# A macaron layer on one core: router logits in column groups, a reordered transition, softplus with its bias in the product

## The edit

The router's logits come from four column groups of TensorE, with the weights stationary (padded to 32 columns) and one group per sequence; ScalarE copies them and TensorE turns them back into token rows. In both blocks they are made for all sequences at once. The bias `b_dt` becomes a row of `w_dt`, against a row of ones that the projection's copy adds. The softplus is max(z, 0) + ln(1 + w) - ((1 + w) - 1 - w) with w = exp(-|z|), where the last terms now go through `dt_sb` by operations with two ALU steps. D's product moves from slot 3 to slot 6 of a sequence, and several pieces of the transition between the first experts and the scan change places.

```diff
             def route(r):
                 act.wait_ge(rt_top, r + 1)
                 nc.scalar.activation(score[:, 0], top[:], ACT.Exp, scale=-1.0).then_inc(rt_exp, 1)
@@ -480,25 +493,27 @@
                 if b > 0:
                     act.wait_ge(c_rows, 16 * b)
                     act.wait_ge(pj_bt, b)
-                nc.scalar.activation(proj, pj_bank(b, 0)[0:R + 2 * N, :], ACT.Copy).then_inc(pj_copy, 1)
+                nc.scalar.activation(proj, pj_bank(b, 0), ACT.Identity, bias=ident[:, R:R + 1]).then_inc(pj_copy, 1)
 
             def project_abs(b, k):
                 act.wait_ge(pj_z, KC * b + k + 1)
                 if b > 0:
-                    act.wait_ge(pj_rest, KC * b)
-                nc.scalar.activation(w_exp[:, k], pj_bank(b, k), ACT.Abs, bias=b_sb[:, k:k + 1]).then_inc(pj_abs, 1)
-                nc.scalar.activation(dt_sb[:, k, seq(b)], pj_bank(b, k), ACT.Relu, bias=b_sb[:, k:k + 1]).then_inc(pj_max, 1)
-
-            def project_exp(b):
-                act.wait_ge(pj_abs, KC * (b + 1))
-                nc.scalar.activation(w_exp[:], w_exp[:], ACT.Exp, scale=-1.0).then_inc(pj_exp, 1)
+                    act.wait_ge(pj_rest, KC * (b - 1) + k + 1)
+                nc.scalar.activation(w_exp[:, k], pj_bank(b, k), ACT.Abs).then_inc(pj_abs, 1)
+                act.wait_ge(pj_abs, KC * b + k + 1)
+                nc.scalar.activation(w_exp[:, k], w_exp[:, k], ACT.Exp, scale=-1.0).then_inc(pj_exp, 1)
+
+            def project_u(b, k):
+                act.wait_ge(pj_exp, KC * b + k + 1)
+                nc.scalar.activation(dt_sb[:, k, seq(b)], w_exp[:, k], ACT.Copy, bias=1.0).then_inc(pj_u, 1)
 
             def project_ln(b):
 
-                act.wait_ge(pj_exp, b + 1)
+                act.wait_ge(pj_exp, KC * (b + 1))
                 if b > 0:
-                    act.wait_ge(pj_sum, KC * b)
-                nc.scalar.activation(log_w, w_exp[:], ACT.Ln, bias=1.0).then_inc(pj_ln, 1)
+                    act.wait_ge(pj_dt, KC * b)
+                for k in (range(KC) if b == 0 else (slice(0, KC),)):
+                    nc.scalar.activation(log_w[:, k], w_exp[:, k], ACT.Ln, bias=1.0).then_inc(pj_ln, 1)
 
             def decay(s):
                 if s >= RING:
@@ -536,12 +551,11 @@
                         ln_copy(1, 7)
                     if more and b != 1 and n == 0:
                         project_copy(b + 1)
-                    late = int(b == 0)
-                    if more and n in (1 + late, 2 + late):
-                        project_abs(b + 1, n - 1 - late)
-                    if more and n == 3 + late:
-                        project_exp(b + 1)
-                    if more and n == 4 + late:
+                    for k in range(KC):
+                        if more and n == ((1, 5), (2, 5))[b == 0][k]:
+                            project_abs(b + 1, k)
+                            project_u(b + 1, k)
+                    if more and n == 6:
                         project_ln(b + 1)
                     if b == 0 and n == 14:
                         project_copy(2)
...
                 ln_copies(0, b)
+                if b >= 2:
+                    shared_tanh(0, 0, b - 2)
+            route_copy(0)
             route(0)
-            for b in range(2):
-                for fo in range(KC):
-                    shared_tanh(0, b, fo)
+            for fo in range(KC):
+                shared_tanh(0, 1, fo)
             routed(0)
             act.wait_ge(a_log_in, 16)
             nc.scalar.activation(a_exp[:], a_in[:], ACT.Exp).then_inc(a_ready, 1)
...
             ln_copies(1, 0)
+            act.wait_ge(consts, 1)
             project_copy(0)
             for k in range(KC):
                 project_abs(0, k)
-            project_exp(0)
             project_ln(0)
-            for fo in range(KC):
-                shared_tanh(0, 3, fo)
-            ln_copies(1, 1)
+            shared_tanh(0, 3, 1)
             act.wait_ge(a_ready, 2)
-            ahead(0)
-            ln_copy(1, 4)
+            act.wait_ge(pj_dt, KC)
+            decay(0)
+            ln_copy(1, 2)
+            outer(0)
+            ln_copy(1, 3)
             for s in range(1, AHEAD):
                 ahead(s)
-            ln_copy(1, 5)
+            for q in (4, 5):
+                ln_copy(1, q)
             for b in range(BATCH):
                 scan(b)
             for fo in range(KC):
                 shared_tanh(1, 0, fo)
             shared_tanh(1, 1, 0)
             ln_copies(2, BATCH - 1)
+            route_copy(1)
             route(1)
...
@@ -620,22 +640,25 @@
                 for q in range(2 * b, 2 * b + 2):
                     ln_transposes(c, q)
 
-            def route(r, b):
-                c = 2 * r
-                if r == 1:
-                    pe.wait_ge(sc_dve, states_by("dve", min(N * (BATCH - 1) + (ROUTES + (N,))[b] + 3, STATES)))
-                pe.wait_ge(ln_xnT, (GT // 2) * c + 2 * b + 2)
-                for i in range(LT * b, LT * (b + 1)):
-                    for k in range(KC):
-                        last = nc.tensor.matmul(LG[r][:, i, :], xnT[:, k, i * P:(i + 1) * P], w_rt[:, k, :],
+            def route(r):
+                pe.wait_ge(ln_xnT, (GT // 2) * (2 * r + 1))
+                for k in range(KC):
+                    for b in range(BATCH):
+                        last = nc.tensor.matmul(LG_T[32 * b:32 * (b + 1), :], w_rt[:, k, :], xnT[:, k, b * L:(b + 1) * L],
                                                 start=(k == 0), stop=(k == KC - 1))
+                last.then_inc(rt_lg, 1)
+
+            def route_turn(r):
+                pe.wait_ge(rt_lgc, r + 1)
+                for i in range(LT):
+                    last = nc.tensor.transpose(Y[:, i * P:(i + 1) * P], lg_sb[:, i * P:(i + 1) * P], ident[:])
                 last.then_inc(rt_logits, 1)
 
...
-            def shared_gate_up(r, b, fo):
+            def shared_gate_up(r, b, fo, halves=(0, 1)):
+                if (r, b, fo) == (0, 1, 1):
+                    pe.wait_ge(rt_read, 1)
                 if (r, b, fo) == (0, 3, 1):
                     pe.wait_ge(sh_x, 6)
                 elif (r, b) == (1, 0):
                     pe.wait_ge(sc_h, STATES - 1 + fo)
                 elif b > 0:
                     pe.wait_ge(sh_hidden, 2 * (BATCH * r + b - 1) + fo + 1)
-                if (r, b) == (0, 2):
+                if (r, b, fo) == (0, 2, 0):
+                    pe.wait_ge(ff_hidden, NR)
+                elif (r, b, fo) == (0, 2, 1):
                     pe.wait_ge(ff_yc, NR)
-                if (r, b) == (0, 3):
-                    pe.wait_ge(ln_xnT, GT // 2 + 2)
-                else:
-                    pe.wait_ge(ln_xnT, (GT // 2) * 2 * r + 2 * b + 2)
-                for w, dst in zip((0, F), shared_banks(r, b, fo)):
+                pe.wait_ge(ln_xnT, (GT // 2) * 2 * r + 2 * b + 2)
+                for h in halves:
                     for k in range(KC):
-                        last = nc.tensor.matmul(dst, w_gu[:, k, SHARED, w + fo * P:w + (fo + 1) * P],
+                        last = nc.tensor.matmul(shared_banks(r, b, fo)[h], w_gu[:, k, SHARED, h * F + fo * P:h * F + (fo + 1) * P],
                                                 xnT[:, k, b * L:(b + 1) * L], start=(k == 0), stop=(k == KC - 1))
-                last.then_inc(sh_gu, 1)
+                if 1 in halves:
+                    last.then_inc(sh_gu, 1)
 
...
                     if s + 2 < STATES:
                         turn_dbx(s + 2)
                     if s == 0:
@@ -838,13 +859,13 @@
                         shared_gate_up(1, 0, 0)
                     if s > 0:
                         add(s - 1)
-                    late = int(b == 0)
-                    if more and n in (late, late + 1):
-                        project_z(b + 1, n - late)
-                    if n == 3:
+                    for k in range(KC):
+                        if more and n == ((0, 4), (1, 4))[b == 0][k]:
+                            project_z(b + 1, k)
+                    if n == 6:
                         skip(b)
-                    if more and n in (8, 10):
-                        turn_dt(b + 1, (n - 8) // 2)
+                    if more and n in (9, 11):
+                        turn_dt(b + 1, (n - 9) // 2)
                     turn = 12 if more else 9
                     if b > 0 and n in (turn, turn + 1):
                         ln_transposes(2, 2 * (b - 1) + n - turn)
...
-                    shared_gate_up(0, 0, 0)
-                if b > 0:
-                    route(0, b - 1)
-            route(0, BATCH - 1)
+                if b in (1, 2):
+                    shared_gate_up(0, 0, b - 1)
+            route(0)
+            route_turn(0)
+            shared_gate_up(0, 1, 0, (0,))
             count(0)
-            shared_gate_up(0, 0, 1)
-            shared_gate_up(0, 1, 0)
+            shared_gate_up(0, 1, 0, (1,))
             shared_down(0, 0)
+            shared_gate_up(0, 1, 1)
             sequence(0)
```

(112 more changed lines are left out.)

58 lines of the change are left out of this document (34 added, 24 removed).

## The computation

```python
x = x + 0.5 * ffn(layernorm(x))
x = x + mamba(layernorm(x))
x = x + 0.5 * ffn(layernorm(x))

def ffn(x):
    logits = x @ router_w                      # 8 experts, one chosen per token
    expert_idx = argmax(logits, -1)
    xs = x * sigmoid(max(logits, -1))[:, None]
    out = sum over e of where(expert_idx == e, (silu(xs @ gate_w[e]) * (xs @ up_w[e])) @ down_w[e], 0)
    return out + silu(x @ shared_gate_w) * (x @ shared_up_w) @ shared_down_w

def mamba(x):
    dt_x, Bm, Cm = split(x @ W_x.T, [64, 80])
    dt = softplus(dt_x @ W_dt.T + b_dt)
    dA = exp(dt * -exp(A_log));  dBx = dt * Bm * x
    h_t = dA_t * h_{t-1} + dBx_t;  y_t = sum over n of h_t * C_t
    return y + x * D
```

## The kernel as it stood

| | |
|---|---|
| time, median of 3 | 526.12 us (524.78 to 528.85) |
| profiled execution, its time | 522.0 us |
| its span | 520.3 us |
| TensorE matmul busy | 437.2 us (84%) |
| VectorE busy | 342.8 us (66%) |
| GpSimd busy | 292.7 us (56%) |
| ScalarE busy | 260.2 us (50%) |
| first recurrence starts | 167.08 us |
| last router's top starts | 395.91 us |

### Its profile

One profiled execution on the slowest core, in us unless ns is written; L12 is line 12 of the kernel. 1 busy time (PEld: TensorE's weight loads), 2 busy tenths in 40 slices (PEclk: granted clock), 3 DMA queues, 4 the chain that ended last, 5 costly groups with the idle time before them and its releaser, 6 DMA issues. The chain is left out here.

```text
span 520.3 us, 7177 instructions
## 1 busy us (share of the span) xinstructions
PE 437.2 (84%) x2264; PEld 306.6 (59%) x2264; DVE 342.8 (66%) x555; ACT 260.2 (50%) x499; POOL 292.7 (56%) x226
## 2 busy tenths in 40 slices
PE   5988899999786785498688868779999998799975
PEld 4745455555444565386677667669846564455543
DVE  5567233433479559989999899999965932233222
ACT  1200233332046599969999999978511112233221
POOL 4303266663233376897998699877910057364723
PEclk9879999999998899989799979989999999799979
DMA  8960127210510031132132212322202542222300
GB/s 286 386 213 24 31 65 233 64 49 29 161 60 3 0 122 66 42 103 83 60 103 84 97 60 91 103 79 82 82 1 76 169 134 75 69 71 85 89 21 28
DMA packets 35507, 47.82 MB, mean 92 GB/s; under 512 B 5386, under 2 KB 24654, under 8 KB 35472
## 3 DMA queue, kind: packets, MB, share of 16 engines
q1 hardware_dynamic: 30208, 36.82, 22.1%
q0 software_dynamic: 5264, 10.56, 6.9%
HBM read 37.35 MB, written 14.60 MB: 100 GB/s over the span
## 5 line engine op out<-in xcount | busy, mean ns | idle before, releaser
L406 POOL TENSOR_TENSOR gs<-hs,c_sb 128x1024 f32<-128x1024 f32 x63 | 148.4, 2372 | 46.7 <-DVE hs L1130 30.3
L1130 DVE TENSOR_TENSOR_SCAN hs<-da,bank 128x1024 f32<-128x1024 f32 x64 | 145.0, 2277 | 8.4 <-PE bank L794 8.3
L695 PE MATMUL bank<-w_gu,tt 128*128 x184 | 94.5, 637 | 14.2 <-ACT tt L465 13.4
L794 PE MATMUL bank<-ident,dbx_t 128*128 128x128 f32 x512 | 73.3, 289 | 35.3 <-DVE hs L1130 29.2
L794 PEld LDWEIGHTS bank<-ident,dbx_t 128*128 128x128 f32 x512 | 60.0, 148 | 50.0 <-DVE hs L1130 38.9
L507 ACT ACTIVATE da<-dt_sb,a_neg 128x511 f32<-128x511 f32 x128 | 85.0, 714 | 7.7 <-DVE hs L1130 7.6
L521 ACT ACTIVATE dbx_t<-dtx_t,h_sb 128x256 f32<-128x256 f32 x194 | 83.8, 498 | 1.5 <-PE bank L794 1.5
L1038 DVE SCALAR_TENSOR_TENSOR q_sb<-th,bank 128x256 f32<-128x256 f32 x46 | 19.4, 421 | 98.2 <-ACT th L460 78.9
L810 PE MATMUL bank<-ident,gs 128*128 128x128 f32 x504 | 70.9, 288 | 8.7 <-POOL gs L406 8.6
L460 ACT ACTIVATE th<-bank,da 128x256 f32<-128x256 f32 x46 | 21.8, 473 | 109.2 <-PE bank L695 96.9
L810 PEld LDWEIGHTS bank<-ident,gs 128*128 128x128 f32 x504 | 61.2, 149 | 11.1 <-POOL gs L406 10.1
(11 more groups left out here) (128 smaller groups left out, 528.2 us busy)
## 6 DMA issues: line engine op xcount, KB each, us to landing
c_sb<-c_dram SPq DMA_DIRECT2D x64, 256.0 KB, 3.1
rows<-xn_no SPq DMA_DIRECT2D x8, 516.0 KB, 5.3
rows<-xn_no SPq DMA_DIRECT2D x1, 2064.0 KB
x_sb<-in_x SPq DMA_DIRECT2D x4, 512.0 KB, 5.9
w_gu<-in_gate_w SPq DMA_DIRECT2D x2, 1024.0 KB, 10.0
w_gu<-in_up_w SPq DMA_DIRECT2D x2, 1024.0 KB, 10.9
w_dn<-in_down_w SPq DMA_DIRECT2D x2, 1024.0 KB, 11.3
xn_no<-token_out SPq DMA_DIRECT2D x4, 512.0 KB, 5.4
```

Of the source, the lines that this page charges most:

```text
L406: nc.gpsimd.tensor_tensor(gs[:, s % 2], hs[:, s % RING], c_sb[:, s % RING].unsqueeze(1).to_broadcast([P, KC, L]), ALU.mult).then_inc(sc_g, 1)
L695: last = nc.tensor.matmul(H[j % 2][:, :], tt[:, j % 2, 2 + k], w_gu[:, k, bass.ds(e, 1), :].squeeze(1), start=(k == 0), stop=(k == KC - 1))
L794: mm = nc.tensor.transpose(DBX[s % 2][:, k, i * P:(i + 1) * P], dbx_t[:, s % TURNS, i, k * P:(k + 1) * P], ident[:])
L1130: nc.vector.tensor_tensor_scan(hs[:, s % RING].rearrange(flat), da[:, s % RING].rearrange(flat), DBX[s % 2][:, :, :].rearrange(flat), 0.0, ...
```

## A guess before measuring

The bound differs by place: DVE's counting chain in the entry router, DVE nearly full before the first scan and in the steady scan. Sum 526 - 3 - 3 - 4 - 2 + 2 = 516, told as 515 us, range 506 to 524.

## Measured

Slower: a run takes 2.1% more time than it did.

The changed kernel takes 531.44 us (median of 10 runs, 528.3 to 535.0) against 524.05 us before (10 runs, 517.17 to 531.48). The ratio is 1.0209 with an interval of 1.0154 to 1.0264. The ratio compares fast executions alone, and the median of 524.05 us also holds slow ones of the kernel before, so the ratio is not the quotient of the two medians.

The account below looks back on a forecast made before the run.

Parts of the forecast that it names:

- 9 us shorter (3, 4 and 2 us): Scan: -3 us at its start, -4 us from softplus passes, -2 us from the last batch's crowded slots.
- Steady scan: Scan bounded by DVE, 49.17 of 51 us busy; softplus per batch 5.4 to about 4.0 us, -4 us over three batches.
- Router products and D's product: Last batch of the scan: both leave its crowded slots, about -2 us.
- Entry router: First router: logits some 1 us later, tanh wait gone, gather about 4 us earlier, shared down product eats one; about -3 us.
- Transition and scan's start: Before first scan passes only move, about 0; behind it waits of 2.37 and 4.94 us shrink, perhaps -3 us.
- ScalarE's extra pass: In the scan, part of the slower case: it makes DVE wait at its earlier softplus slot.
- The slow side: Column groups run serially, routers about 5 us later, DVE waits for ScalarE: about 530 us; slower by over 1% 0.08.
- Last router: Logits behind shared product and a turn, top about 4 us later, PE waits for one-hot; about +2 us at experts' start.

## Looking back

### Why the prediction was wrong

**The main cause.** The change was forecast at 515 us, faster than 526; it measured 531.44 us, 1.0209 times the kernel before. What made it slower are two places in TensorE's list during the scan: the turns of dt at slots 9 and 11 instead of 8 and 10, and D's diagonal product at slot 6 instead of 3. With these two put back and all else as changed, the kernel took 520.96 us beside 520.69 us before (ratio 1.0042, interval 0.9983 to 1.0100), and the scan fell from 222.8 to 215.3 us (209.9 before). Each alone gave little (219.8 and 221.5 us). The passes with both operands in SBUF are the smaller part: with two of their three kinds altered as well the scan was 211.8 us and the ratio 1.0000 (0.9939 to 1.0060). The two intervals overlap, so this last step is seen in the scan's length, not in the time. The scan is where the forecast failed: it was to become 9 us shorter (3, 4 and 2 us) and became 12.8 us longer. The slots don't hide the forecast gain either: with them back and the passes altered, the kernel is level with before and not 10 us faster.

**Turns of dt: a step that the sum left out.** These are TensorE's transposes of dt, which VectorE needs for dt times x of the next sequence. The prediction had no term for moving them one slot later. At slot 10 the second turn stands behind the sum of step 9; at slot 11 behind that of step 10, whose product GpSimd makes only after normalising the last sequence. The changed kernel's timeline in the first sequence (start, length, engine, line, [idle before]):

```profile
213.19 4.85 POOL L364 TENSOR_SCALAR xn_no<-x_sb,mv,rstd 128x256 f32<-128x256 f32 x4
...
220.41 1.97 PE L833 MATMUL bank<-ident,gs 128*128 128x128 f32 x8 [3.58 <-POOL gs L416]
...
222.17 1.06 PE L802 MATMUL bank<-ident,dt_sb 128*128 128x128 f32 x4
...
223.26 0.69 DVE L1125 TENSOR_TENSOR dtx_t<-bank,xn_no 128x512 f32<-128x512 f32 x1 [5.42 <-PE bank L802]
```

GpSimd normalises until 218.04 us, then makes the product, TensorE waits 3.58 us for it, turns dt at 222.17 us, and VectorE has waited 5.42 us. Behind that wait TensorE's granted clock was 0.50, and the sum took 1.97 us where the one before it took 1.04. With the turns alone put back this second turn came 47.6 instead of 58.2 us after the first recurrence, VectorE's waits for turns fell from 9.4 to 0.3 us, and the first sequence took 63.4 instead of 68.0 us.

**Steady scan: VectorE bounds it, so shorter softplus passes give -4 us. Wrong in two ways.** First, the passes did not get shorter: softplus inside the scan took 16.3 us of VectorE in three sequences before (4.0 + 4.2 + 4.0 + 4.1) and 18.9 us after (7.7 + 4.1 + 7.1). The duration was taken from a pass that reads one operand from SBUF and writes to PSUM. With both operands in SBUF a pass is held up beside GpSimd's products: 0.67 us at its shortest, 7.24 us with the turns alone put back, while passes with one operand in PSUM took 0.67 and 0.70 us in the middle of such products. The Trainium skill, "SBUF — State Buffer", section "Who interferes with whom", states that a VectorE instruction with two SBUF inputs contends with a GpSimd instruction that reads SBUF, and calls this contention an exclusive lock. The traces agree that the pass is held up, but the one of 7.24 us lasted through the rest of a run of four products (it ended 0.55 us after the last), not only through the one under way. Second, a busy share of 49.17 in 51 us did not mean that freed time is won: with both slots back and the other passes short, making the last sum against PSUM took 9.1 us off it, and the two middle sequences became only 3.4 us shorter together, while in the same steps GpSimd has its normalisation and products back to back. The reverse was seen too: with only the two slots put back, softplus took 23.9 us, 5 us more than in the changed kernel, and the scan was still 7.5 us shorter.

**Router products and D's product leave the last sequence's crowded slots: about -2 us. For D's product the opposite.** The rows around it, before and after:

```profile
348.20 2.22 PE L820 MATMUL bank<-q_sb,xnT 128*128 128x128 f32 x16
...
349.55 2.69 DVE L940 TENSOR_SCALAR xn_no<-x_sb,mv,rstd 128x256 f32<-128x256 f32 x4
...
353.06 2.29 DVE L1130 TENSOR_TENSOR_SCAN hs<-da,bank 128x1024 f32<-128x1024 f32 x1 [0.43 <-PE bank L794]
```

```profile
365.46 2.27 DVE L1154 TENSOR_TENSOR_SCAN hs<-da,bank 128x1024 f32<-128x1024 f32 x1
...
366.24 2.91 PE L843 MATMUL bank<-q_sb,xnT 128*128 128x128 f32 x16
...
370.07 2.29 DVE L1154 TENSOR_TENSOR_SCAN hs<-da,bank 128x1024 f32<-128x1024 f32 x1 [2.33 <-PE bank L817]
```

In slot 3 of the last sequence D's product (L820) lay under a recurrence and VectorE's normalisation, behind which VectorE waited 0.43 us; in slot 6 (L843) only 1.5 of its 2.91 us lay under a recurrence, and VectorE waited 2.33 us for the turned outer products. Put back alone, it shortened that sequence from 49.0 to 46.7 us. The router products are gone in all altered kernels; with both slots back and the passes altered the last sequence took 44.1 us, only 0.7 less than before, so nothing near 2 us is seen of their leaving.

**Entry router: about -3 us. Right mechanism, too large.** The logits came 1.1 us later (top at 28.96 after 27.87 us) and the gather 4.3 us earlier, as forecast. The column groups do overlap: the 16 instructions of 512 columns take 1.92 us, where 8 such of the shared product take 3.60 us. This fits what the Trainium skill says in "TensorEngine Tiling (Array Packing)", "Key Properties", that different tiles can run in parallel. But TensorE stood idle for 4.75 us before the last shared down products, and in the 3.3 us that followed its granted clock was 0.50, the lower of its two levels (1.2 GHz); they took 6.72 us instead of 3.72. The row of before, and the window after (the granted clock is the third number from the end):

```profile
48.79 3.72 PE L664 MATMUL bank<-w_dn,gs 128*128 128x256 f32 x16 [2.13 <-DVE gs L951]
```

```profile
44.70:48.00 3.30, 3.30 (x8) 2.67 (x9) 0.00 (x0) 0.00 (x0) 2.69 (x3) 0.50 0.26 67
```

So the experts' first products started 1.1 us earlier (52.20 after 53.29 us), not 3.

**Transition and scan's start: 0 and -3 us forecast, right in sum and not in its parts.** The first recurrence came 3.1 us earlier (1.1 to 3.1 us earlier over the changed kernel and its seven variants), 1.1 of which are the entry's; so the transition, put at nothing, gave some 2 us in this execution. In the scan's start the wait for B's transposes (4.94 us) went. In its place VectorE waits 3.37 us at the earlier softplus slot for ScalarE's extra pass, which the prediction named as a way to the slow side. It wasn't: the step after that the sequence was 1.0 us ahead of before again (step 5 at 25.2 us after the first recurrence, against 26.2 us), so this part gave 1 us of the 3. The slow side that the prediction named, about 530 us, was met in the number by luck: its other condition, column groups that run one after another, did not come either.

**Last router: +2 us forecast at the experts' start, +2.6 us measured there** (50.5 after 47.9 us from the scan's end; +3.2 us at the first gather). Top came 4.3 us later counted from the scan's end, as foreseen, and TensorE waited 1.7 us for the one-hot. The entry and the scan's earlier start, together 3.1 us, balance it.

What stays open: why the second and third sequence stay at 51 to 55 us in every run, whatever was put back. The changed kernel's 1.8 us in each of them were not taken apart beyond the passes. Why the two slots give more together (7.5 us of scan) than singly (3.0 and 1.3 us) is only in part clear: 2.2 us of it lie in the last sequence, whose normalisation got through between GpSimd's products in that one execution. And TensorE's mean granted clock in the scan was 0.94 before, 0.89 in the changed kernel and 0.92 with both slots back; what of the slowdown came through the lower clock behind TensorE's waits was not separated from the waits.

### What to carry to other kernels

Before a piece is moved by one slot in an in-order list, look up what the piece now in front of it waits for; one slot later can mean behind another engine's longest piece of work (here a normalisation of 4.85 us). A pass's duration may be carried over only to a pass with operands in the same memories: next to a busy GpSimd, keep one of VectorE's two operands in PSUM (0.67 to 0.70 us here, against up to 7.24). Put several moves back together as well as singly, since singly they gave 3.0 and 1.3 us of scan and together 7.5.

### What the runs showed of the hardware that was not expected

A VectorE pass with both operands in SBUF could stay held up through GpSimd's products where these followed each other without a pause: 512 columns took 7.24 us, from the second product of a run of four to 0.55 us after the fourth, while passes with one operand in PSUM took 0.67 and 0.70 us within a run of five. Two such operands are not the only way to be held up: the normalisation in scalar form, which reads one tensor from SBUF, took 4.7 us beside two products without a pause, and 2.7 us where GpSimd paused for 1.19 us between them. With the same pause of 1.19 us the normalisation with both operands in SBUF took 3.07 us instead of 5.17. In the one pair of traces that shows this, TensorE's granted clock was 0.50 some 4 us before the pause, and 1.00 at that place in the other, so it seems that a slower engine made the pass next door faster.
